# Sorting tokens by expert: 32 indirect stores of rows replaced by sorted token numbers and one indirect load per expert tile

## The chip, the cores and the metric

The kernel runs on one core of one Trainium2 chip. The metric is the device time of one execution in microseconds (us). Each time comes with the span of a profiled execution, which is the part of it that the profile covers.

## The reference

The model is a two-layer decoder on x of 8 x 256 tokens with 256 features: per layer an attention, a cross attention and a feed-forward, each added to x after a layer norm. Only the two feed-forwards matter here. Each is a mixture of 8 experts of which every token takes 2:

```python
x = x + _L0_ffn_ref(_layernorm(x, axis=-1), Wr, Wg, Wu, Wd)

def _L0_ffn_ref(x, Wr, Wg, Wu, Wd):
    probs = jax.nn.softmax(x @ Wr, axis=-1)
    topk_w, topk_idx = jax.lax.top_k(probs, K)            # K = 2 of E = 8
    topk_w = topk_w / jnp.sum(topk_w, axis=-1, keepdims=True)
    output = jnp.zeros_like(x)
    for i in range(E):
        sel = topk_idx == i
        w_i = jnp.sum(topk_w * sel.astype(x.dtype), axis=-1, keepdims=True)
        h = jax.nn.silu(x @ Wg[i]) * (x @ Wu[i])          # 256 -> 256
        output = output + w_i * (h @ Wd[i])
    return output
```

The feed-forward of the second layer has the same shape, with gelu in place of silu, a scaled router input and a scale per expert. Everything is float32.

## The kernel before

`program` runs six stages one after the other, with a barrier of all engines between them: gdn, xat0, ffn0, att1, xat1, ffn1. The tokens stay in `x_sb`, 16 tiles of 128 tokens. In the profile both feed-forwards carry the name ffn; ffn0 ("layer 0" in what follows) runs from about 3103 to 3367 us and ffn1 ("layer 1") from about 4259 to the end.

A feed-forward consists of four blocks, and each block ends with a barrier of all engines:

- `norm_rows` (L296): layer norm into `rows`, router products. SP issues the loads of all expert weights here (L303, the list `ahead`), and in layer 0, ahead of them, a fill of the whole DRAM tensor `sorted_x` with zeros (`rt_zero`, 4992 KB).
- `router` (L205): softmax and the rank of each expert for each token.
- `place` (L415): where each (token, slot) goes. Every token has two slots, so 4096 pairs are sorted by expert, with each expert's part rounded up to tiles of 128 rows: at most STILES = 39 tiles. DVE computes this as a chain in which every operation waits for the one before (`after`), with three small products on PE between. The results are `where` (the sorted place of each token and slot, int32), `owner` (the expert of each sorted tile) and `weight`. DVE waits for three constants from DRAM (L418 to L420, semaphore `loaded`) before L459.
- `sorted_experts` (L509): POOL issues 32 indirect stores (L516), each of which writes 128 rows of `rows` to the places `where` in `sorted_x`. SP waits for all of them (semaphore `spread`), then loads sorted tiles of 128 rows (L529) into NX = 6 buffers `xs`, the first six at once and each later one when PE has turned the tile that held its buffer. PE works on tile j in the order turn_x(j + 2) (L550), gate_up(j + 1) (L559), turn_h(j) (L568), down(j - 1) (L576), with ACT and DVE copying and multiplying between (L600, L606, L612; L630, L636). SP stores each result tile to `sorted_y` (L536). When all are stored POOL issues 32 indirect loads `yg` (L523), and DVE adds each, with its weight, to `x_sb` (L650).

Of the kernel before, what the change touches and what calls it, by code (L numbers as in the profile page):

```python
# [21 lines left out]
def bcast(ap, shape):  # L22
    return ap.broadcast_to(shape)
# [370 lines left out]
def place(nc, name, c, ins, rank, wc, where, weight, owner):  # L394

    with ExitStack() as ctx:
# [14 lines left out]
        past, owner_f = sb("past", [P, STILES, E]), sb("owner_f", [P, STILES])  # L411
        ps_c, ps_r = ps("ps_c", [P, E]), ps("ps_r", [P, TILES, E])
        loaded, tri_set, step, counted, ranked = sem("loaded"), sem("tri_set"), sem("step"), sem("counted"), sem("ranked")
        flat = lambda t: t[:, :, :].rearrange("p t e -> p (t e)")
        with nc.Block() as block:  # L415
            @block.sync
            def _(sp):
                sp.dma_start(steps[:, :], ins["rt_steps"].partition_broadcast(P)).then_inc(loaded, 16)  # L418
                sp.dma_start(upto[:, :, :], ins["rt_upto"].partition_broadcast(P)).then_inc(loaded, 16)
                sp.dma_start(tile_no[:, :], ins["rt_tile_no"].partition_broadcast(P)).then_inc(loaded, 16)  # L420

            @block.gpsimd
# [15 lines left out]

            @block.vector
            def _(dve):  # L440
# [16 lines left out]
                dve.wait_ge(loaded, 48)  # L457
# [15 lines left out]
                after(dve.tensor_reduce(where_f[:, :, :], part[:, :, :, :], AX.X, ALU.add))  # L473
                after(dve.tensor_copy(where[:, :, :], where_f[:, :, :]))
# [4 lines left out]
                after(dve.tensor_copy(owner[:, :], owner_f[:, :]))  # L479
                after(dve.tensor_tensor(wpart[:, :, :, :], is_k[:, :, :, :], bcast(wc[:, :, :].unsqueeze(1), [P, SLOTS, TILES, E]),  # L480
# [4 lines left out]
def sorted_experts(nc, name, c, x_sb, rows, where, weight, owner, wgu, wdn, w_loaded, filled, func, xs_d, ys_d):  # L485

    with ExitStack() as ctx:
# [13 lines left out]
        spread = sem("spread")  # L501
# [7 lines left out]
        with nc.Block() as block:  # L509
            @block.gpsimd  # L510
            def _(pool):
                if filled is not None:
                    pool.wait_ge(filled, 16)
                for t in range(TILES):
                    for k in range(SLOTS):
                        pool.indirect_dma_start(xs_d, bass.IndirectOffsetOnAxis(ap=where[:, k, t:t + 1], axis=0),  # L516
                                                rows[:, t, :], None).then_inc(spread, 16)
# [9 lines left out]
            def _(sp):  # L527
                def load(j):
                    sp.dma_start(xs[:, j % NX, :], xs_d[j * P:(j + 1) * P, :]).then_inc(xs_loaded[j % NX], 16)  # L529

                sp.wait_ge(spread, 16 * SLOTS * TILES)
                for j in range(NX):
                    load(j)
                for j in range(STILES):
                    sp.wait_ge(y_copied, j + 1)
                    sp.dma_start(ys_d[j * P:(j + 1) * P, :], y[:, j % 4, :]).then_inc(y_stored[j % 4], 16)  # L536
                    if j + NX < STILES:
                        sp.wait_ge(x_turned, j + 1)
                        load(j + NX)
# [115 lines left out]
def ffn(nc, name, c, x_sb, ins, layer, lists, fill):  # L655
    with ExitStack() as ctx:
# [2358 lines left out]
def program(nc, ins, out, phases=("gdn", "xat0", "ffn0", "att1", "xat1", "ffn1")):  # L3015
    with ExitStack() as ctx:
# [7 lines left out]
        lists = [nc.dram_tensor(n, (STILES * P, D), F32, kind="Internal").ap() for n in ("sorted_x", "sorted_y")]  # L3024
        stages = {"ffn0": lambda: ffn(nc, "ffn0", c, x_sb, ins, 0, lists, True),
# [4 lines left out]
                  "ffn1": lambda: ffn(nc, "ffn1", c, x_sb, ins, 1, lists, "ffn0" not in phases)}  # L3030
# [7 lines left out]
def laid_out(inputs):  # L3038
# [11 lines left out]
    o["rt_zero"] = np.zeros((P, D), np.float32)  # L3050
# [25 lines left out]
```

## Time and profile before

| | us |
|---|---|
| median of 3 runs | 4540.81 (4539.09 to 4543.63) |
| the profiled execution | 4538.11 |
| its span | 4536.4 |
| PE busy | 3689.1 (81% of the span) |
| DVE busy | 2974.7 (66%) |
| ACT busy | 1912.3 (42%) |
| POOL busy | 1303.3 (29%) |
| mean granted PE clock | 0.902 of full speed |

PE is the matrix engine, PEld its weight loads, DVE the vector engine, ACT the scalar engine, POOL the engine that issues the indirect DMAs, and SP the one that issues the others; SPq stands for SP's queue. The profile counts the issue of an indirect DMA as POOL's busy time, but not the transfer. The granted clock is told in parts of full speed: 1.00 is 2.4 GHz and 0.50 is 1.2 GHz.

### The profile page before, as it was taken

The numbers are of one execution on the slowest core, as the hardware profiler recorded it, in microseconds if no ns is written. First come the engines' busy times: TensorE is split into PE (matmuls) and PEld (weight loads), VectorE is DVE, ScalarE is ACT, GpSimd is POOL, SyncE is SP. The second block draws the span as 40 slices with busy tenths as digits, with TensorE's granted clock in tenths as the row PEclk, the third lists the DMA queues.
The fourth block names the chain that finished last, engine by engine and source line by source line (L and its number), as shares of the span: only waits on it lengthen the run. The fifth ranks groups of instructions, "written<-read, shape, count | busy, mean of one in ns | idle before, by whom it ended". The sixth has DMA issues, their size and how long they took to land. (4 is left out here: it accounts for less than half of the span.)

```text
span 4536.4 us, 79141 instructions
## 1 busy us (share of the span) xinstructions
PE 3689.1 (81%) x30462; PEld 2332.0 (51%) x30462; DVE 2974.7 (66%) x5420; ACT 1912.3 (42%) x3750; POOL 1303.3 (29%) x1273
## 2 busy tenths in 40 slices
PE   5999999929999999999879999994848995666454
PEld 3544444417777887777634444442423553444332
DVE  4799999965555555555567766764246876999612
ACT  3655555514444444444425555562213552222221
POOL 1344444445555555555300000002141000000022
PEclk8999999969999999999979989995868997888677
DMA  3555555544444444444243443323225311111123
GB/s 100 170 198 177 177 177 188 176 140 129 129 129 125 129 129 129 125 127 126 80 131 100 108 105 88 89 70 123 87 81 180 93 56 63 58 58 58 57 89 95
DMA packets 515051, 527.53 MB, mean 116 GB/s; under 512 B 291960, under 2 KB 431104, under 8 KB 494976
## 3 DMA queue, kind: packets, MB, share of 16 engines
q1 hardware_dynamic: 508544, 505.79, 36.3%
q0 software_dynamic: 6144, 16.79, 1.2%
q8 instruction: 241, 3.95, 0.4%
q14 instruction: 122, 1.00, 0.1%
HBM read 339.85 MB, written 187.31 MB: 116 GB/s over the span
## 5 line engine op out<-in xcount | busy, mean ns | idle before, releaser
L2252 ACT ACTIVATE xat_ex<-xat_SC 128x1024 f32<-128x1024 f32 (+1 forms) x416 | 426.0, 1024 | 391.0 <-PE xat_SC L2163 375.4
L1043 DVE SCALAR_TENSOR_TENSOR gdn_f_cv<-gdn_f_PJ,gdn_f_cw,gdn_f_cv 128x510 f32<-128x510 f32 (+2 forms) x768 | 523.7, 736 | 68.6 <-ACT gdn_f_cv L995 68.6
L931 PE MATMUL gdn_f_PJ<-gdn_f_wq,gdn_xnT 128*64 128x256 f32 x4096 | 485.6, 385 | 55.6 <-DVE gdn_f_cv L1043 34.5
L931 PEld LDWEIGHTS gdn_f_PJ<-gdn_f_wq,gdn_xnT 128*64 128x64 f32 x4096 | 277.6, 137 | 309.0 <-DVE gdn_f_cv L1043 101.7
L2312 DVE TENSOR_SCALAR xat_ex<-xat_ex,xat_high 128x1024 f32<-128x1024 f32 (+1 forms) x416 | 308.2, 750 | 154.3 <-ACT xat_ex L2252 151.8
L995 ACT ACTIVATE gdn_f_cv<-gdn_f_PJ,gdn_f_cw 128x512 f32<-128x512 f32 x256 | 175.6, 686 | 330.7 <-PE gdn_f_PJ L931 330.7
L2184 PE MATMUL xat_PV<-xat_ex,xat_vv 128*17 128x256 f32 (+1 forms) x3328 | 276.5, 406 | 26.6 <-DVE xat_ex L2312 26.6
L2163 PE MATMUL xat_SC<-xat_qst,xat_kst 96*128 96x256 bf16 (+1 forms) x1664 | 266.1, 285 | 30.5 <-DMA xat_kst<-xat_k_parts 30.2
L942 PE MATMUL gdn_f_ZB<-gdn_f_wz,gdn_xnT 128*128 128x512 f32 x512 | 253.9, 618 | 0.0
L1470 PE MATMUL gdn_m_bank<-gdn_m_wo,gdn_m_ogT 128*128 128x256 f32 x1024 | 251.5, 389 | 0.7 <-ACT gdn_m_ogT L1577 0.7
L2163 PEld LDWEIGHTS xat_SC<-xat_qst,xat_kst 96*128 96x128 bf16 (+1 forms) x1664 | 148.2, 102 | 198.6 <-issue 129.5
L1142 POOL TENSOR_TENSOR gdn_f_sq<-gdn_f_kqv 128x512 f32<-128x512 f32 x128 | 146.1, 1161 | 326.3 <-ACT gdn_f_kqv L1004 326.3
L2118 POOL TENSOR_TENSOR xat_rstd<-xat_mv,xat_eps_t 128x2 f32<-128x2 f32 x8 | 4.4, 548 | 811.5 <-DVE xat_mv L2362 811.5
L1470 PEld LDWEIGHTS gdn_m_bank<-gdn_m_wo,gdn_m_ogT 128*128 128x128 f32 x1024 | 186.5, 192 | 24.4 <-ACT gdn_m_ogT L1577 1.1
L1356 PE MATMUL gdn_m_bank<-gdn_m_kqv 128*128 128x256 f32 x512 | 134.0, 385 | 79.4 <-DMA gdn_m_kqv<-gdn_kqv_d 79.4
L630 DVE TENSOR_TENSOR ffn_ex_h<-ffn_ex_ps_gu,ffn_ex_act_g 128x256 f32<-128x256 f32 x78 | 33.1, 425 | 246.5 <-ACT ffn_ex_act_g L606 246.5
L2663 DVE TENSOR_REDUCE att_mx<-att_MB 128x2 f32<-128x512 f32 x256 | 173.1, 708 | 26.0 <-PE att_MB L2559 23.3
L2640 ACT ACTIVATE att_es<-att_SC 128x1024 f32<-128x1024 f32 x128 | 130.7, 1025 | 130.5 <-PE att_SC L2592 128.4
L1660 DVE TENSOR_TENSOR gdn_m_zk<-gdn_m_z,gdn_m_kdc 128x512 f32<-128x512 f32 x64 | 44.7, 698 | 212.5 <-ACT gdn_m_z L1556 212.5
L2843 PE MATMUL xat_TB<-ident,xat_att 128*128 128x128 f32 (+1 forms) x208 | 46.4, 374 | 160.9 <-DVE xat_att L2989 160.9
L2974 DVE MAX8 xat_top<-xat_work 128x8 f32<-128x1601 f32 x96 | 174.6, 1819 | 0.0
L1004 ACT ACTIVATE gdn_f_kqv<-gdn_f_cv 128x512 f32<-128x512 f32 x256 | 153.1, 631 | 48.6 <-DVE gdn_f_cv L1043 47.4
(366 smaller groups left out, 8378.3 us busy)
## 6 DMA issues: line engine op xcount, KB each, us to landing
gdn_kqv_d<-gdn_f_kqv SPq DMA_DIRECT2D x64, 1024.0 KB, 7.0
gdn_m_kqv<-gdn_kqv_d SPq DMA_DIRECT2D x64, 1024.0 KB, 5.2
xat_kst<-xat_k_parts SPq DMA_DIRECT2D x144, 256.0 KB, 4.9
gdn_sz_d<-gdn_f_sz SPq DMA_DIRECT2D x64, 512.0 KB, 3.6
gdn_m_gcb<-gdn_gc_rows SPq DMA_DIRECT2D x128, 256.0 KB, 4.2
gdn_m_sz<-gdn_sz_d SPq DMA_DIRECT2D x64, 512.0 KB, 3.3
xat_k_parts<-xat_parts SPq DMA_DIRECT2D x24, 768.0 KB, 3.6
gdn_f_wq<-in_gdn_wq SPq DMA_DIRECT2D x8, 1536.0 KB, 7.2
```

What stands on the lines that cost most here:

```text
L931: mm = pe.matmul(PJ[q % NPJ][64 * m:64 * m + 64, k, :], xnT[:, kt, t0:t0 + 64], wq[:, g % 2, kt, which, m * T:(m + 1) * T], start=(kt == 0 ...
L942: mm = pe.matmul(ZB[j % 2][:, :], xnT[:, kt, t0:t0 + P], wz[:, g % 2, kt, :], start=(kt == 0), stop=(kt == KT - 1))
L995: act.activation(cv[:, q % NPJ, :, :], PJ[q % NPJ][:, :, :], ACT.Copy, scale=cw[:, q // 32, q % 8, TAPS - 1:TAPS]).then_inc(tap3_done, 1)
L1004: act.activation(kqv[:, n % 2, :, e, :], cv[:, q % NPJ, :, :], ACT.Silu).then_inc(silu_done, 1)
L1043: ins_ = dve.scalar_tensor_tensor(out=cv[:, q % NPJ, :, s:T], in0=PJ[q % NPJ][:, :, 0:T - s], scalar=cw[:, g, e, j:j + 1], in1=cv[:, q % N ...
L1470: mm = pe.matmul(KS[:, cc * D:(cc + 1) * D], ogT[:, cc, u, :], wo[:, (i // B) % 2, u, :], start=(u == 0), stop=(u == VH - 1))
L2163: mm = pe.matmul(SC[g % 2][0:r, a, :], kst[:, s, k0:k0 + r], qst[:, s, hh, :], start=True, stop=True)
L2184: mm = pe.matmul(PV[quad // 2][a * 32:a * 32 + HD + 1, quad % 2 * T:(quad % 2 + 1) * T], vv[0:r, b % 2, j, hh, :], ex[0:r, g % NE_, a, :], ...
L2252: act.activation(ex[0:r, g % NE_, :, :], SC[g % 2][0:r, :, :], ACT.Exp, scale=0.25).then_inc(exped, 1)
L2312: dve.tensor_scalar(e, e, float(np.exp(-CLIP)), high[0:r, b, j:j + 1], ALU.max, ALU.min).then_inc(clipped, 1)
L2663: dve.tensor_reduce(mx[:, b % 2, t, a * NH + 2 * hp:a * NH + 2 * hp + 2], bank[:, :].rearrange("p (h t) -> p h t", h=2), AX.X, ALU.max).th ...
L2974: step(r, dve.max(top[:, t, r, :], left))
```

## The change

`place` now computes, besides `where`, its inverse: `token[p, j]`, the number of the token whose row stands in lane p of sorted tile j. For every (token, slot) DVE finds the tile (`tile_f`, by comparing `where_f` with the tile boundaries in `reached`) and the lane (`lane_f`). For each of the 32 columns of `where` it then writes two one-hot factors: `at_lane` (128 lanes x 128) and `at_tile` (128 x 39, multiplied by the token's number). PE adds up the 32 products `at_lane`^T `at_tile` in `ps_n`, four chunks of eight, each released by `found`. DVE casts the sum to `token`. Places that no token takes get number 0, so that their rows are those of token 0. The one-hot factors hold each place once, so the sums are exact.

In the same block SP loads two more constants (`rt_lane`, `rt_number`) and stores all normalised rows unsorted to DRAM (`rows_x`, 2048 KB). In `sorted_experts` POOL issues one indirect load of 128 rows per expert tile straight into `xs`, in place of the 32 indirect stores; SP's 39 loads and the wait for `spread` go, and so does the fill of layer 0. The store of results, the final gathers and the work of PE, ACT and DVE on each tile stay.

```diff
-def place(nc, name, c, ins, rank, wc, where, weight, owner):
+def place(nc, name, c, ins, rows, rank, wc, where, weight, owner, token, rows_d):
...
+                sp.dma_start(lane[:, :], ins["rt_lane"].partition_broadcast(P)).then_inc(loaded, 16)
+                sp.dma_start(number[:, :], ins["rt_number"]).then_inc(loaded, 16)
+                sp.dma_start(rows_d.rearrange("(t p) d -> p t d", p=P), rows[:, :, :]).then_inc(rows_stored, 16)
+                sp.wait_ge(rows_stored, 16)
...
+                pool.memset(reached[:, :, :, STILES], 0.0).then_inc(past_set, 1)
...
+                for n in range(SLOTS * 2):
+                    k, h = n // 2, n % 2
+                    pe.wait_ge(found, n + 1)
+                    for t in range(h * HALF, (h + 1) * HALF):
+                        mm = pe.matmul(ps_n[:, :], at_lane[:, k, t, :], at_tile[:, k, t, :],
+                                       start=(n == 0 and t == 0), stop=(n == SLOTS * 2 - 1 and t == TILES - 1))
+                mm.then_inc(token_done, 1)
...
-                dve.wait_ge(loaded, 48)
+                dve.wait_ge(loaded, 80)
...
+                after(dve.scalar_tensor_tensor(out=reached[:, :, :, 0:STILES].rearrange("p k t j -> p (k t) j"),
+                                               in0=bcast(tile_no[:, :].unsqueeze(1), [P, SLOTS * TILES, STILES]),
+                                               scalar=float(P),
+                                               in1=bcast(where_f[:, :, :].rearrange("p k t -> p (k t)").unsqueeze(2),
+                                                         [P, SLOTS * TILES, STILES]), op0=ALU.mult, op1=ALU.is_le))
+                after(dve.tensor_reduce(tile_f[:, :, :], reached[:, :, :, 0:STILES], AX.X, ALU.add))
+                after(dve.scalar_tensor_tensor(out=lane_f[:, :, :], in0=tile_f[:, :, :], scalar=-float(P),
+                                               in1=where_f[:, :, :], op0=ALU.mult, op1=ALU.add))
+                dve.wait_ge(past_set, 1)
+                for k in range(SLOTS):
+                    for h in range(2):
+                        t = slice(h * HALF, (h + 1) * HALF)
+                        after(dve.tensor_tensor(at_tile[:, k, t, :], reached[:, k, t, 0:STILES], reached[:, k, t, 1:STILES + 1],
+                                                ALU.subtract))
+                        dve.tensor_tensor(at_lane[:, k, t, :], bcast(lane_f[:, k, t].unsqueeze(2), [P, HALF, P]),
+                                          bcast(lane[:, :].unsqueeze(1), [P, HALF, P]), ALU.is_equal)
+                        dve.tensor_tensor(at_tile[:, k, t, :], at_tile[:, k, t, :],
+                                          bcast(number[:, t].unsqueeze(2), [P, HALF, STILES]), ALU.mult).then_inc(found, 1)
                 after(dve.tensor_copy(where[:, :, :], where_f[:, :, :]))
...
+                dve.wait_ge(token_done, 1)
+                after(dve.tensor_copy(token[:, :], ps_n[:, :]))
...
-                if filled is not None:
-                    pool.wait_ge(filled, 16)
-                for t in range(TILES):
-                    for k in range(SLOTS):
-                        pool.indirect_dma_start(xs_d, bass.IndirectOffsetOnAxis(ap=where[:, k, t:t + 1], axis=0),
-                                                rows[:, t, :], None).then_inc(spread, 16)
+                for j in range(STILES):
+                    if j >= NX:
+                        pool.wait_ge(x_turned, j - NX + 1)
+                    pool.indirect_dma_start(xs[:, j % NX, :], None, rows_d,
+                                            bass.IndirectOffsetOnAxis(ap=token[:, j:j + 1], axis=0)).then_inc(xs_loaded[j % NX], 16)
...
-                def load(j):
-                    sp.dma_start(xs[:, j % NX, :], xs_d[j * P:(j + 1) * P, :]).then_inc(xs_loaded[j % NX], 16)
-
-                sp.wait_ge(spread, 16 * SLOTS * TILES)
-                for j in range(NX):
-                    load(j)
                 for j in range(STILES):
                     sp.wait_ge(y_copied, j + 1)
                     sp.dma_start(ys_d[j * P:(j + 1) * P, :], y[:, j % 4, :]).then_inc(y_stored[j % 4], 16)
-                    if j + NX < STILES:
-                        sp.wait_ge(x_turned, j + 1)
-                        load(j + NX)
...
-        filled = c["sem"](f"{name}_filled") if fill else None
-        xs_d, ys_d = lists
+        token = sb("token", [P, STILES], I32)
+        rows_d, ys_d = lists
         ahead = []
-        if fill:
-            zeros = bcast(ins["rt_zero"].unsqueeze(1), [P, STILES, D])
-            ahead.append((xs_d.rearrange("(j p) d -> p j d", p=P), zeros, filled))
...
+    o["rt_lane"] = (np.arange(P) - P).astype(np.float32)
+    o["rt_number"] = (P * np.arange(TILES)[None, :] + np.arange(P)[:, None]).astype(np.float32)
```

## Rows read from the trace of the kernel before

**Rows 1.** The first line of the page: the span.

```profile
span 4536.4 us, 79141 instructions
```

**Rows 2.** Stretches: us; PE, PEld, DVE, ACT, POOL busy (x instructions); clock; DMA share; GB/s.

```profile
3143.00:3150.00 7.00, 0.90 (x4) 0.61 (x3) 5.04 (x17) 0.00 (x0) 0.00 (x0) 0.50 0.01 2
...
4311.00:4352.00 41.00, 0.00 (x0) 0.00 (x0) 0.00 (x0) 0.00 (x0) 30.80 (x32) 0.50 0.28 99
...
4360.00:4470.00 110.00, 110.00 (x435) 67.23 (x434) 30.58 (x72) 37.33 (x110) 0.00 (x0) 1.00 0.27 81
```

**Rows 3.** Timeline, `place`'s end to the experts: start, us, engine, line [idle before].

```profile
3149.26 0.42 DVE L482 TENSOR_REDUCE ffn_weight<-ffn_pl_wpart 128x32 f32<-128x256 f32 x1
...
3195.04 1.23 PE L550 MATMUL ffn_ex_ps_x<-ident,ffn_ex_xs 128*128 128x128 f32 x4 [51.13 <-DMA ffn_ex_xs<-sorted_x]
...
4310.16 0.42 DVE L482 TENSOR_REDUCE ffn_weight<-ffn_pl_wpart 128x32 f32<-128x256 f32 x1
4311.75 1.15 POOL L516 DMA_INDIRECT sorted_x<-ffn_rows,ffn_where  x1 [10.19 <-POOLq L415]
...
4351.15 0.96 POOL L516 DMA_INDIRECT sorted_x<-ffn_rows,ffn_where  x1 [0.30 <-issue]
4353.56 2.70 SPq L529 DMA_DIRECT2D ffn_ex_xs<-sorted_x  x6
...
4355.61 1.28 PE L550 MATMUL ffn_ex_ps_x<-ident,ffn_ex_xs 128*128 128x128 f32 x4 [51.01 <-DMA ffn_ex_xs<-sorted_x]
...
4356.97 3.72 PE L559 MATMUL ffn_ex_ps_gu<-ffn_wgu,ffn_ex_xT 128*128 x4
```

**Rows 4.** Timeline, layer 1: the first final gathers and their first use.

```profile
4479.51 0.99 POOL L523 DMA_INDIRECT ffn_ex_yg<-sorted_y,ffn_where  x1 [127.40 <-DMA sorted_y<-ffn_ex_y]
4480.80 0.96 POOL L523 DMA_INDIRECT ffn_ex_yg<-sorted_y,ffn_where  x1 [0.30 <-issue]
...
4482.34 0.49 DVE L650 SCALAR_TENSOR_TENSOR x_sb<-ffn_ex_yg,ffn_weight,x_sb 128x256 f32<-128x256 f32 x1 [5.40 <-DMA ffn_ex_yg<-sorted_y,ffn_where]
```

**Rows 5.** DMA issues: count, KB each, median us from issue to landing.

```profile
ffn_ex_xs<-sorted_x SPq DMA_DIRECT2D x78, 128.0 KB, 2.2
...
sorted_x<-in_rt_zero SPq DMA_DIRECT2D x1, 4992.0 KB, 20.3
...
ffn_ex_yg<-sorted_y,ffn_where POOLq DMA_INDIRECT x64, 2.7
```

**Rows 6.** Timeline, start of `place` in layer 1: constants and their first use.

```profile
4301.36 0.44 SPq L419 DMA_DIRECT2D ffn_pl_upto<-in_rt_upto  x1
...
4301.85 0.43 SPq L420 DMA_DIRECT2D ffn_pl_tile_no<-in_rt_tile_no  x1
...
4305.03 0.29 DVE L459 TENSOR_TENSOR ffn_pl_full<-ffn_pl_ps_c,ffn_pl_steps 128x128 f32<-128x128 f32 x1 [1.80 <-DMA ffn_pl_tile_no<-in_rt_tile_no]
```

**Rows 7.** Timeline, layer 1: DVE instructions that show a price.

```profile
4292.66 1.23 DVE L254 TENSOR_TENSOR ffn_rt_ge<-ffn_rt_p 128x1024 f32<-128x1024 f32 x1 [0.38 <-ACT ffn_rt_p L226]
...
4297.70 1.22 DVE L258 TENSOR_REDUCE ffn_rank<-ffn_rt_ge 128x128 f32<-128x1024 f32 x1
...
4308.02 0.18 DVE L474 CAST ffn_where<-ffn_pl_where_f 128x32 int32<-128x32 f32 x1
4308.23 0.48 DVE L475 TENSOR_TENSOR ffn_pl_past<-ffn_pl_ends,ffn_pl_tile_no 128x312 f32<-128x312 f32 x1
```

**Rows 8.** Timeline, weight loads of small products: 64 columns, then 8.

```profile
20.39 3.53 PEld L164 LDWEIGHTS gdn_ln_ps_e<-gdn_ln_w,gdn_xnT 128*128 128x128 f32 x16
...
4283.82 2.68 PEld L357 LDWEIGHTS ffn_ln_ps_e<-ffn_ln_w,ffn_ln_xT 128*128 128x128 f32 x12
```

**Rows 9.** Busy time by stretches: PE in `norm_rows`, then as the experts begin.

```profile
4269.00:4279.00 10.00, 10.00 (x53) 10.00 (x53) 3.18 (x10) 7.24 (x29) 0.13 (x1) 0.50 1.01 391
...
4359.00:4360.00 1.00, 1.00 (x3) 0.40 (x2) 0.00 (x0) 0.00 (x0) 0.00 (x0) 0.50 0.00 0
...
4361.00:4362.00 1.00, 1.00 (x3) 0.38 (x2) 0.42 (x1) 0.38 (x2) 0.00 (x0) 1.00 0.00 0
```

More of the change, by code:

```diff
@@ L411, in place @@
         past, owner_f = sb("past", [P, STILES, E]), sb("owner_f", [P, STILES])
+        lane, number = sb("lane", [P, P]), sb("number", [P, TILES])
+        reached, tile_f = sb("reached", [P, SLOTS, TILES, STILES + 1]), sb("tile_f", [P, SLOTS, TILES])
+        lane_f = sb("lane_f", [P, SLOTS, TILES])
+        at_lane, at_tile = sb("at_lane", [P, SLOTS, TILES, P]), sb("at_tile", [P, SLOTS, TILES, STILES])
         ps_c, ps_r = ps("ps_c", [P, E]), ps("ps_r", [P, TILES, E])
+        ps_n = ps("ps_n", [P, STILES])
+        HALF = TILES // 2
+        found, token_done, past_set, rows_stored = sem("found"), sem("token_done"), sem("past_set"), sem("rows_stored")
         loaded, tri_set, step, counted, ranked = sem("loaded"), sem("tri_set"), sem("step"), sem("counted"), sem("ranked")
@@ L482, in _, with sorted_experts @@
                 after(dve.tensor_reduce(weight[:, :, :], wpart[:, :, :, :], AX.X, ALU.add))
-def sorted_experts(nc, name, c, x_sb, rows, where, weight, owner, wgu, wdn, w_loaded, filled, func, xs_d, ys_d):
+def sorted_experts(nc, name, c, x_sb, where, weight, owner, token, wgu, wdn, w_loaded, func, rows_d, ys_d):
     with ExitStack() as ctx:
@@ L500, in sorted_experts @@
         ps_o = [ps(f"ps_o{k}", [P, 512]) for k in range(2)]
-        spread = sem("spread")
         xs_loaded = [sem(f"xs_loaded{k}") for k in range(NX)]
@@ L652, in _, with ffn @@
                 dve.wait_ge(x_added, SLOTS * TILES)
-def ffn(nc, name, c, x_sb, ins, layer, lists, fill):
+def ffn(nc, name, c, x_sb, ins, layer, lists):
     with ExitStack() as ctx:
@@ L680, in ffn @@
             router(nc, name + "_rt", c, logits, wc, rank, ssq=ssq, expert_scale=ins["L1_es"])
-        place(nc, name + "_pl", c, ins, rank, wc, where, weight, owner)
-        sorted_experts(nc, name + "_ex", c, x_sb, rows, where, weight, owner, wgu, wdn, w_loaded, filled,
-                       ACT.Gelu_apprx_tanh if layer else ACT.Silu, xs_d, ys_d)
+        place(nc, name + "_pl", c, ins, rows, rank, wc, where, weight, owner, token, rows_d)
+        sorted_experts(nc, name + "_ex", c, x_sb, where, weight, owner, token, wgu, wdn, w_loaded,
+                       ACT.Gelu_apprx_tanh if layer else ACT.Silu, rows_d, ys_d)
 HV, HK, DH = 32, 16, 128
@@ L3023, in program @@
             load_x(nc, ins["x"], x_sb, sem)
-        lists = [nc.dram_tensor(n, (STILES * P, D), F32, kind="Internal").ap() for n in ("sorted_x", "sorted_y")]
-        stages = {"ffn0": lambda: ffn(nc, "ffn0", c, x_sb, ins, 0, lists, True),
+        lists = [nc.dram_tensor(n, (r * P, D), F32, kind="Internal").ap() for n, r in (("rows_x", TILES), ("sorted_y", STILES))]
+        stages = {"ffn0": lambda: ffn(nc, "ffn0", c, x_sb, ins, 0, lists),
                   "gdn": lambda: gdn(nc, "gdn", c, x_sb, ins),
@@ L3029, in program @@
                   "xat1": lambda: xattn1(nc, "xat1", c, x_sb, ins),
-                  "ffn1": lambda: ffn(nc, "ffn1", c, x_sb, ins, 1, lists, "ffn0" not in phases)}
+                  "ffn1": lambda: ffn(nc, "ffn1", c, x_sb, ins, 1, lists)}
         for ph in phases:
@@ L3049, in laid_out @@
     o["rt_tile_no"] = np.arange(STILES).astype(np.float32)
-    o["rt_zero"] = np.zeros((P, D), np.float32)
+    o["rt_lane"] = (np.arange(P) - P).astype(np.float32)
+    o["rt_number"] = (P * np.arange(TILES)[None, :] + np.arange(P)[:, None]).astype(np.float32)
     o["L0_Wr"] = rows(a["L0_ffn_Wr"])
```

## The prediction

> **What bounds the kernel now.** The change touches only the two feed-forward layers, so I read no whole-kernel share. I read first the busy time by stretches, to see which stretch of a layer has which engine working; then the timeline from the last instruction of `place` to the first of the experts, to see what ends each wait; then the DMA issues with their time to landing; then single instructions for prices. The stretches [rows 2] show two kinds of time. From 4311 to 4352 us PE, DVE and ACT do nothing and POOL alone is busy: it issues the 32 indirect stores. From 4360 to 4470 PE is busy all of the time at full clock, and 72 DVE instructions (two per expert tile) make it 36 tiles in 110 us, 3.06 us a tile: the experts are bound by PE. The timeline [rows 3] gives the first kind exactly. In layer 1 `place` ends at 4310.16 + 0.42 = 4310.58. POOL starts its first store at 4311.75 and its last at 4351.15, 39.40 us for 31 steps, 1.27 us each. The loads of the sorted rows leave SP at 4353.56, once the last store has landed, and PE turns the first tile at 4355.61: 45.0 us after the end of `place`, in which nothing is computed. In layer 0 the same wait runs from 3149.68 to 3195.04, 45.4 us. Mean 45.2; this is what the change attacks, twice.
>
> **What is removed.** The 32 stores with the wait for the last landing, and the 39 plain loads from SP. What takes their place on the path is short: POOL still comes out of the block end 1.17 us after `place` [rows 3], and issues a gather of 128 rows. The same form exists already, L523 [rows 4]: it starts at 4479.51, its data is used at 4482.34, 2.83 us later, and the next is issued 1.29 us after it. The first indirect DMA after the block end takes 1.15 us on POOL [rows 3] where a later one takes 0.99 [rows 4], so I add 0.2. First tile turned: 1.17 + 2.83 + 0.2 = 4.2 us after `place`. The second tile follows 1.4 us behind the first, because POOL issues one gather at a time; from first turn to first gate product it is 1.36 us now [rows 3] and will be 1.4 + 0.5 (one turn at the low clock) = 1.9, so +0.6. After that the loads are hidden: POOL needs 1.29 us for one tile, PE 3.06, with six buffers. New on POOL's queue are the waits for x_turned. Behind them stand only the next loads, and after all of them the final gathers, which wait for the last stored output anyway. The landing of a gather (2.7 us [rows 5]) against that of a plain load (2.2) is 0.5 us and within six buffers' cover; without buffers it would cost 0.5 x 39 = 20 us a layer. Gain of this part: 45.2 - 4.2 - 0.6 = 40.4 us a layer.
>
> **What is added: the loads of constants.** DVE stands still for 1.80 us in `place` until the third constant has landed [rows 6]: this DMA ends a wait. The change waits for five. The issues are 0.49 us apart, so the fifth lands 1.0 us later at an equal landing time. Landing differs by size: bounds 0.5 and 2.0, I take 0.9, near the bare spacing. The store of all normalised rows (2 MB) goes out behind them. The 4992 KB fill landed in 20.3 us [rows 5], so 2048 KB need about 8.3, about 12 us into a `place` that now lasts over 25: hidden, and only the block end and nobody on SP's queue stands behind it. If `place` were over at once it would cost those 8 us.
>
> **What is added: DVE.** I count from 4308.02, the start of the int cast of `where` [rows 7]; before, 2.56 us remain from there to 4310.58. An elementwise operation of 1024 elements takes 1.23 us and one of 312 takes 0.48 [rows 7], so 1.05 ns per further element. `reached` (1248 elements): 1.23 + 224 x 1.05 ns = 1.47. The reduction of 1248 the same, 1.46. `lane_f` (32) 0.18. With 0.03 to 0.04 behind each, DVE is at 3.2 us. A chunk is 0.48 + 0.04 + 1.23 + 0.48 = 2.23 us, so `found` comes at 5.4, 7.7, 9.9 and 12.1. The rest up to the wait for `token_done` (where, past, owner: 0.18 + 0.48 + 0.48 + 0.18 + 0.18 and gaps) ends at 13.8.
>
> **What is added: PE.** 32 products, each in two passes (the last six products of `norm_rows` are 12 instructions [rows 8]), so 64 pairs of a 128-column weight load and a 39-column pass. The trace has no 39-column product, but one on each side: with 8 columns 12 weight loads take 2.68 us, 0.22 each; with 64 columns 16 take 3.53 us, also 0.22 [rows 8]. Both are set by the weight load, so 39 columns cost 0.22 too: a chunk is 3.5 us, longer than DVE's 2.23, and PE is the bound. 5.5 + 64 x 0.22 = 19.6, and 19.8 with the last pass. DVE's 6 us wait there is new; behind it stand the cast of `token` (0.2) and the two operations for `weight` (0.42 each), so `place` ends at 20.9 instead of 2.56: +18.4. Bounds: a gate product of 512 columns takes 3.72 / 4 = 0.93 us at the low clock [rows 3], so a pass of 39 columns 0.07; if it did not overlap with the weight load, +4.5 us; if the clock were full from the first product, DVE's last chunk plus 16 passes at half of 0.22 would end it at 14.0, -5.8 us. `norm_rows` is the nearest row: the same engine and operands in the same layer, PE busy without a break from 4269 to 4279 at a granted clock of 0.50, which is 1.2 GHz [rows 9]. I take the low clock.
>
> The Trainium skill, TensorE: Matmul & The Clock Gate, Part 1, says that the throttled clock is the default and sustained matmul activity releases it. The ten busy microseconds at 0.50 disagree with that; the experts agree with it, where the clock stands at 0.50 at 4359 and at 1.00 at 4361 [rows 9], five microseconds after PE's first work. By the rule the time would come out as in the second case below.
>
> **At nothing.** Layer 0's fill disappears. It landed 20.3 us after its issue [rows 5], over 25 us ahead of the first store. The weights behind it were there by 3143 (DMA share 0.01 from then on [rows 2]) and are first used at 3195, in the new order at about 3174. The POOL memset of 32 elements per lane runs while POOL idles for 10 us [rows 3]; uncovered, some 0.3 us.
>
> **Sum.** A layer: -40.4 + 18.4 + 0.9 = -21.1 us; two: -42.2. From the profiled execution's 4538.1 (span 4536.4 [rows 1], 1.7 around it) that gives 4495.9. The median of the runs is 2.7 above that execution, 4540.8, so the forecast for the median is 4498.6.
>
> **The cases.**
> 1. Forecast, PE at the low clock through the products: 4498.6. Chance 0.70.
> 2. The clock rises during the products. In the experts it took about 5 us of work [rows 3, 9]. Then 22 of the 64 passes are slow; the rest run at 0.11 behind DVE's chunks and end near 15.1 instead of 19.8, 4.7 us a layer, and up to 2 us more a layer if it still holds as the experts begin. 4498.6 - 9.4 = 4489, down to 4485. For it: the experts' rise. Against it: `norm_rows`, whose products look most like these. 0.15.
> 3. Products dearer than 0.22 (no overlap of the weight load), or the constants landing late: +4.5 and +1.1 a layer at most, 4499 to 4510. Against it: equal cadence at 8 and at 64 columns. 0.11.
> 4. Slower than before: gathers in the expert loop run one at a time, each paying issue and landing, 1.29 + 2.7 = 4.0 us against PE's 3.06, so 0.93 x 39 = 36 us a layer and 2 x (36 - 21) = +30: 4571. It decides from 0.54 us a tile, a period above 3.6 us. Against it: gathers L523 leave every 1.29 us or less though each lands after 2.7 [rows 4, 5], so they overlap. 0.03.
> 5. The change does not do what it says: the first tile still waits for all six first loads or for the store of rows. Five more gathers at 1.27 are 6.3 us a layer, 12.7 in all: 4511. PE waits for one buffer's own semaphore, so this is unlikely. 0.01.
>
> **Range and chances.** 4484 to 4511: from case 2 with the clock kept, to case 3 with both its bounds (4510) and case 5's 4511. What can be told from no change is 0.2%, 9 us. Faster by more: 0.96. Within: 0.01. Slower: 0.03.
>
> **What would show it.** The wait from the end of `place` to the first turn: 4 us, not 45. `place` longer by 19 us, with 64 passes 0.22 us apart, granted clock 0.50, and DVE idle about 6 us ahead of the cast of `token`. The first constant-dependent DVE operation idle 2.7 us instead of 1.8. The experts still at 3.06 us a tile, with PE busy throughout. Wrong if PE shows waits for gathers inside the expert loop, if a chunk of products takes much more or less than 3.5 us, or if the block end of `place` waits for the store of rows.

## The result and the profile after

The median after is 4498.29 us (4494.12 to 4502.96, 4 runs) beside 4542.22 (4539.09 to 4544.67, 4 runs) of the kernel before in the same session: ratio 0.9904, 95% interval 0.9887 to 0.9921, 43.9 us less. The forecast was 4498.6. The profiled execution took 4494.12; the first line of its page, as [rows 1]:

```profile
span 4492.4 us, 79378 instructions
```

The whole difference of the spans is 44.0 us, but single executions also differ by some us in stages that the change doesn't touch. So I measure each feed-forward by itself: from SP's load of the router weights (L299) to SP's first load of the next stage or, in layer 1, to the store of the output. The timeline of SP after the change:

```profile
3104.89 0.35 SPq L299 DMA_DIRECT2D ffn_ln_w<-in_L_Wr  x1
...
3347.80 0.33 SPq L1837 DMA_DIRECT2D att_pp_w<-in_a_q  x1
...
4236.98 0.34 SPq L299 DMA_DIRECT2D ffn_ln_w<-in_L_Wr  x1
...
4484.11 0.39 SPq L78 DMA_DIRECT2D out<-x_sb  x1
```

Layer 0 is 242.9 us long and layer 1 247.1; the same points are 263.6 and 268.0 us apart before. So the change takes 20.7 and 20.9 us from the layers, forecast 21.1 each. The rest of the 44.0 lies in the untouched stages: the time ahead of layer 0 is 1.0 longer, that between the layers 3.3 shorter. Over all kernels below the same two stretches went from 3103.8 to 3113.0 and from 889.2 to 893.3 us, so every "per layer" figure that follows is this length less that of the kernel after the change, and medians of whole runs are trusted to a few us only. Each length comes from one profiled execution. How far two equal layers can differ shows below, where a layer that an edit doesn't touch is 0.6 us longer; smaller differences aren't told apart.

The timeline after, from the constants of `place` in layer 1 to the first expert tile (as [rows 3], [rows 6] and [rows 7]):

```profile
4283.06 0.29 DVE L478 TENSOR_TENSOR ffn_pl_full<-ffn_pl_ps_c,ffn_pl_steps 128x128 f32<-128x128 f32 x1 [2.91 <-DMA ffn_pl_number<-in_rt_number]
...
4286.05 1.46 DVE L493 SCALAR_TENSOR_TENSOR ffn_pl_reached<-ffn_pl_tile_no,ffn_pl_where_f 128x1248 f32<-128x1248 f32 x1
4287.54 1.45 DVE L498 TENSOR_REDUCE ffn_pl_tile_f<-ffn_pl_reached 128x32 f32<-128x1248 f32 x1
...
4289.77 1.23 DVE L507 TENSOR_TENSOR ffn_pl_at_lane<-ffn_pl_lane_f,ffn_pl_lane 128x1024 f32<-128x1024 f32 x1
4290.91 0.48 DVE L509 TENSOR_TENSOR ffn_pl_at_tile<-ffn_pl_at_tile,ffn_pl_number 128x312 f32<-128x312 f32 x1
...
4291.44 13.73 PEld L454 LDWEIGHTS ffn_pl_ps_n<-ffn_pl_at_tile,ffn_pl_at_lane 128*128 128x128 f32 x64 [10.21 <-DVE ffn_pl_at_tile L509]
4291.44 13.87 PE L454 MATMUL ffn_pl_ps_n<-ffn_pl_at_tile,ffn_pl_at_lane 128*128 128x39 f32 x64 [9.92 <-DVE ffn_pl_at_tile L509]
...
4292.96 0.48 DVE L509 TENSOR_TENSOR ffn_pl_at_tile<-ffn_pl_at_tile,ffn_pl_number 128x312 f32<-128x312 f32 x1
...
4305.42 0.20 DVE L518 CAST ffn_token<-ffn_pl_ps_n 128x39 int32<-128x39 f32 x1 [6.34 <-PE ffn_pl_ps_n L454]
...
4306.12 0.42 DVE L521 TENSOR_REDUCE ffn_weight<-ffn_pl_wpart 128x32 f32<-128x256 f32 x1
4307.68 1.12 POOL L553 DMA_INDIRECT ffn_ex_xs<-rows_x,ffn_token  x1 [29.07 <-POOLq L422]
4309.10 0.95 POOL L553 DMA_INDIRECT ffn_ex_xs<-rows_x,ffn_token  x1 [0.30 <-issue]
...
4310.79 0.66 PE L578 MATMUL ffn_ex_ps_x<-ident,ffn_ex_xs 128*128 128x128 f32 x2 [5.47 <-DMA ffn_ex_xs<-rows_x,ffn_token]
...
4311.85 0.69 PE L578 MATMUL ffn_ex_ps_x<-ident,ffn_ex_xs 128*128 128x128 f32 x2 [0.41 <-DMA ffn_ex_xs<-rows_x,ffn_token]
...
4312.64 3.78 PE L587 MATMUL ffn_ex_ps_gu<-ffn_wgu,ffn_ex_xT 128*128 x4
```

`place` ends at 4306.54 and the first tile is turned at 4310.79: 4.25 us in place of 45.0 (layer 0: 4.42). The 64 passes of the one-hot products stand in one group of 13.87 us, and DVE waits 6.34 us for them ahead of the cast of `token`.

The busy time by stretches after (columns as in [rows 2]): the products, the loop of the experts in both layers, and the last microsecond at the low clock with the one behind it.

```profile
4291.00:4305.00 14.00, 13.56 (x64) 13.56 (x64) 7.85 (x15) 0.00 (x0) 0.00 (x0) 0.50 0.00 0
3190.00:3280.00 90.00, 90.00 (x360) 55.69 (x359) 25.51 (x60) 30.58 (x90) 25.58 (x28) 1.00 0.29 85
4330.00:4420.00 90.00, 90.00 (x359) 55.59 (x358) 25.51 (x60) 30.58 (x90) 24.60 (x26) 1.00 0.28 82
...
4316.00:4317.00 1.00, 1.00 (x4) 0.76 (x3) 0.13 (x1) 0.50 (x2) 0.70 (x2) 0.50 0.17 66
4317.00:4318.00 1.00, 1.00 (x3) 0.38 (x2) 0.29 (x1) 0.25 (x1) 0.69 (x2) 0.96 0.46 131
```

PE is at work for all of 90 us in both loops, so no gather is waited for there. 60 DVE instructions, two per tile, are 30 tiles in 90 us, 3.0 us a tile. (The 3.06 of the prediction counts whole instructions in a stretch of 110 us. From result copy to result copy, 15 tiles further on, it is 45.3 us before and after, 3.02 a tile.) The DMA issues after (as [rows 5]):

```profile
rows_x<-ffn_rows SPq DMA_DIRECT2D x2, 2048.0 KB, 7.8
ffn_ex_xs<-rows_x,ffn_token POOLq DMA_INDIRECT x78, 2.7
```

### The profile page after: what moved, and what is told of

Same layout as the page of the kernel before. It is cut to its first block and busy times, and to the rows that moved or that the text cites. A ratio compares the mean times of both kernels' runs of the same rounds, so it can differ in the third digit from the quotient of the medians.

```text
span 4492.4 us, 79378 instructions
## 1 busy us (share of the span) xinstructions
PE 3715.3 (83%) x30590; PEld 2357.4 (52%) x30590; DVE 2998.5 (67%) x5452; ACT 1911.7 (43%) x3750; POOL 1317.3 (29%) x1289
## 5 line engine op out<-in xcount | busy, mean ns | idle before, releaser
L1349 POOL TENSOR_TENSOR gdn_m_oss<-gdn_m_oss,gdn_EQ 128x4 f32<-128x4 f32 x128 | 26.1, 204 | 500.4 <-ACT gdn_m_junk L1594 500.4
```

## The experiments

The label of each expectation is that of the kernel. Diffs are against the kernel after the change if nothing else is said. The measured lengths:

| kernel | median us (range) | ratio to before (95%) | layer 0, layer 1 against after |
|---|---|---|---|
| after | 4498.29 (4494.12 to 4502.96) | 0.9904 (0.9887 to 0.9921) | 0 |
| added half alone | 4580.25 (4578.44 to 4581.94) | 1.0084 (1.0067 to 1.0101) | +40.5, +41.2 |
| products doubled | 4524.78 (4522.01 to 4526.43) | 0.9959 (0.9945 to 0.9973) | +14.2, +13.9 |
| wide products ahead | 4499.52 (4493.17 to 4505.59) | 0.9906 (0.9889 to 0.9922) | +1.0, -3.0 |
| gathers one at a time | 4518.76 (4508.67 to 4535.29) | 0.9953 (0.9938 to 0.9969) | +16.7, +9.3 |
| fill kept | 4497.62 (4496.62 to 4499.43) | 0.9900 (0.9883 to 0.9916) | +0.6, +0.6 |
| order | 4495.72 (4491.03 to 4498.14) | 0.9891 (0.9875 to 0.9908) | -2.8, -2.6 |
| bf16 | 4487.44 (4486.26 to 4493.83) | 0.9876 (0.9859 to 0.9892) | -5.4, -5.6 |
| bf16 and order | 4488.83 (4480.03 to 4492.33) | 0.9875 (0.9855 to 0.9895) | -6.4, -6.3 |
| fewer DVE operations | 4484.81 (4479.64 to 4491.03) | 0.9876 (0.9853 to 0.9899) | -8.0, -8.5 |
| the same, PE kept at work | 4486.19 (4481.55 to 4488.30) | 0.9881 (0.9860 to 0.9901) | -10.0, -10.3 |

**The added half alone.** `place` computes `token` as after; stores, loads and fill are those of before, and `token` isn't used.

```diff
-                for j in range(STILES):
-                    if j >= NX:
-                        pool.wait_ge(x_turned, j - NX + 1)
-                    pool.indirect_dma_start(xs[:, j % NX, :], None, rows_d, ...)
+                for t in range(TILES):
+                    for k in range(SLOTS):
+                        pool.indirect_dma_start(xs_d, bass.IndirectOffsetOnAxis(ap=where[:, k, t:t + 1], axis=0),
+                                                rows[:, t, :], None).then_inc(spread, 16)
```

> The added half of the change without the removed half: place computes the token numbers, loads the two constants and stores the rows, but the experts are fed by the 32 indirect stores and the 39 plain loads as before, with the fill of layer 0. If the gain is the store wait alone and the added half costs what the changed kernel's trace shows (17.9 us of longer place and 1.2 us of longer constant wait a layer), this is before + 38 = 4580 us, and the wait from the end of place to the first turn is 45 us again. If part of the gain came from elsewhere (the experts' loads leaving SP, the missing fill, the rows written in another place), the time is clearly off 4580, by that part.

Against before its layers are 19.8 and 20.4 us longer, and the ratio to before is 1.0084. The timeline of this kernel in layer 1:

```profile
4350.08 0.42 DVE L521 TENSOR_REDUCE ffn_weight<-ffn_pl_wpart 128x32 f32<-128x256 f32 x1
4351.66 1.15 POOL L555 DMA_INDIRECT sorted_x<-ffn_rows,ffn_where  x1 [29.93 <-POOLq L422]
...
4395.65 1.09 PE L589 MATMUL ffn_ex_ps_x<-ident,ffn_ex_xs 128*128 128x128 f32 x4 [46.37 <-DMA ffn_ex_xs<-sorted_x]
```

From the end of `place`, 4350.50, to the first turn are 45.2 us again. So the two halves add up about as the sum took them: adding costs 19.8 and 20.4 a layer (forecast 18.4 + 0.9 = 19.3), and what the loads take away is 40.5 and 41.2 a layer, the difference of this kernel to the one after the change (forecast 40.4). Each is somewhat larger than forecast, by up to 1.1 us; for that I have no row.

**The products doubled.** Each one-hot product runs twice, the first time into a second PSUM tile.

```diff
+                        for to in (ps_n2, ps_n):
-                        mm = pe.matmul(ps_n[:, :], at_lane[:, k, t, :], at_tile[:, k, t, :],
+                            mm = pe.matmul(to[:, :], at_lane[:, k, t, :], at_tile[:, k, t, :],
...
```

> Every one-hot product is made twice, the second time into a PSUM tile that nobody reads: 64 more passes a layer. If PE is the bound of the product stretch, at 0.215 us a pass, place grows by 13.7 us a layer: changed kernel + 27.5 = 4526. If DVE were the bound, only the last chunk's extra 16 passes would show, 3.4 us a layer: 4505. If twice the work raised the clock inside the stretch, the granted clock would show 1.00 before its end and the growth would be under 10 us a layer.

Timeline of this kernel, layer 0, and the busy time of the stretch:

```profile
3153.89 27.53 PE L456 MATMUL ffn_pl_ps_n<-ffn_pl_at_tile,ffn_pl_at_lane 128*128 128x39 f32 x128 [10.14 <-DVE ffn_pl_at_tile L511]
...
3181.52 0.20 DVE L520 CAST ffn_token<-ffn_pl_ps_n 128x39 int32<-128x39 f32 x1 [20.00 <-PE ffn_pl_ps_n L456]
```

```profile
3155.00:3181.00 26.00, 26.00 (x123) 26.00 (x124) 6.32 (x13) 0.00 (x0) 0.00 (x0) 0.50 0.00 1
```

64 more passes cost 13.66 us more in the trace (0.213 each, although PE now works for 27.5 us without a break), and DVE's wait grows from 6.3 to 20.0: every microsecond of these products is on the path. The clock stays at 0.50 over twice the work.

**Wide products ahead.** Between the products of `rank` and the first one-hot product, PE, idle there, runs 14 products of 512 columns whose result isn't used.

```diff
+                for n in range(14):
+                    pe.matmul(ps_w[:, :], c["ones"][:, :], rows[:, 2 * (n % 8):2 * (n % 8) + 2, :].rearrange("p t d -> p (t d)"),
+                              start=True, stop=True)
```

> 14 products of 512 columns, results unread, fill PE's 10 us of idle time in place ahead of the first one-hot product. Theory of the prediction (the narrow products only keep the clock they find, and the wide ones raise it as the first gate products do): the granted clock is 1.00 when the one-hot products begin, a pass takes about 0.11 us, PE keeps up with DVE and place ends about 5.8 us a layer earlier: 4498 - 11.6 = 4486. Rival: the one-hot products let the clock fall again, or set their own pace whatever the clock (a pass stays at 0.21): then the time stays at 4498 or is up to 2 us longer if the wide products run over the first chunk.

Busy time by stretches of this kernel, layer 0:

```profile
3155.00:3156.00 1.00, 1.00 (x4) 0.51 (x3) 0.96 (x2) 0.00 (x0) 0.00 (x0) 1.00 0.00 0
3163.00:3164.00 1.00, 1.00 (x12) 1.00 (x11) 0.93 (x4) 0.00 (x0) 0.00 (x0) 1.00 0.00 0
3164.00:3165.00 1.00, 1.00 (x7) 1.00 (x7) 0.70 (x3) 0.00 (x0) 0.00 (x0) 0.50 0.00 0
...
4302.00:4304.00 2.00, 2.00 (x21) 2.00 (x20) 1.97 (x4) 0.00 (x0) 0.00 (x0) 1.00 0.00 0
```

and its timeline:

```profile
3146.79 13.96 PE L452 MATMUL ffn_pl_ps_w<-ffn_rows,ones 128*128 128x512 f32 x28
...
3160.59 10.59 PE L458 MATMUL ffn_pl_ps_n<-ffn_pl_at_tile,ffn_pl_at_lane 128*128 128x39 f32 x64
...
4301.48 8.25 PE L458 MATMUL ffn_pl_ps_n<-ffn_pl_at_tile,ffn_pl_at_lane 128*128 128x39 f32 x64
```

At 1.00 twenty weight loads take 2.00 us, 0.10 each: half of 0.215, so these passes do scale with the clock. But it falls while they run. In layer 0 it is at 0.50 from 3164, some 3.5 us after the last wide product, with PE busy all the while; in layer 1 it falls at about 4307.5, 6 us after the last wide product. The 64 passes take 10.6 and 8.25 us instead of 13.87. The wide ones also ran over the first chunks: they ended at 3160.6, where the first chunk had been ready at 3157.1 (4301.5 against 4299.1 in layer 1), which eats all of the gain in layer 0. This edit doesn't show in the median. Both theories were half right: the clock was up when the one-hot products began and halved their passes, and it fell while PE was 100% busy with them.

**Gathers one at a time.** POOL waits for each gather to land before it issues the next.

```diff
                     pool.indirect_dma_start(xs[:, j % NX, :], None, rows_d, ...)
+                    pool.wait_ge(xs_loaded[j % NX], 16 * (j // NX + 1))
```

> POOL waits for each gathered tile to land before it issues the next: the fourth case of the prediction, made on purpose. As that case was priced (issue 1.29 plus landing 2.7, 4.0 us a tile against PE's 3.02) the time is 4498 + 2 x 36 = 4570 and PE waits in every tile. Rival: the 2.7 us are counted from the start of the issue, so that a gather alone has a period of about 3.0 us: then PE's 3.02 still covers it, and only the first tiles come later (the second by 1.7 us, the third by up to 3.4): 4500 to 4506.

Timeline of POOL in this kernel, layer 0:

```profile
3185.61 0.94 POOL L553 DMA_INDIRECT ffn_ex_xs<-rows_x,ffn_token  x1 [2.03 <-DMA ffn_ex_xs<-rows_x,ffn_token]
3188.61 0.94 POOL L553 DMA_INDIRECT ffn_ex_xs<-rows_x,ffn_token  x1 [2.05 <-DMA ffn_ex_xs<-rows_x,ffn_token]
...
3204.37 0.94 POOL L553 DMA_INDIRECT ffn_ex_xs<-rows_x,ffn_token  x1 [2.08 <-DMA ffn_ex_xs<-rows_x,ffn_token]
3208.99 0.94 POOL L553 DMA_INDIRECT ffn_ex_xs<-rows_x,ffn_token  x1 [3.68 <-DMA ffn_ex_xs<-rows_x,ffn_token]
...
3226.77 0.94 POOL L553 DMA_INDIRECT ffn_ex_xs<-rows_x,ffn_token  x1 [2.07 <-DMA ffn_ex_xs<-rows_x,ffn_token]
3231.90 0.94 POOL L553 DMA_INDIRECT ffn_ex_xs<-rows_x,ffn_token  x1 [4.18 <-DMA ffn_ex_xs<-rows_x,ffn_token]
```

and PE's waits in it from 3172 to 3350 (us in total, times, longest):

```profile
PE ffn_ex_ps_x L579 <- DMA ffn_ex_xs<-rows_x,ffn_token: 12.3, 7, 5.6
```

beside the same in the kernel after the change from 3170 to 3350, and one microsecond of the busy time of this kernel:

```profile
PE ffn_ex_ps_x L578 <- DMA ffn_ex_xs<-rows_x,ffn_token: 6.2, 2, 5.6
...
3257.00:3258.00 1.00, 1.00 (x3) 0.48 (x2) 0.00 (x0) 0.00 (x0) 0.00 (x0) 0.50 0.21 74
```

Neither 4570 nor 4500 to 4506 came. The price of the rival was wrong: a gather alone mostly has a period of 3.0 us, not 4.0, as the 2.7 us to the landing run from the start of the issue and hold its 0.94. That is just PE's pace. What costs time here are single gathers that land late: periods of 4.62 and 5.13 us stand in the fence, and from the first gather to the last the mean period is 3.36 us in layer 0 and 3.08 in layer 1. In layer 0 PE's idle time also has a second price: behind the gather that was awaited until 3255.17 the granted clock is 0.50 for about 3.4 us. After the change up to six loads are in flight, and PE waits for the first two tiles alone; if single loads land late there too, the buffers cover them. So overlap is worth 9 to 17 us a layer, not 36, and the kernel is still faster than before.

**Fill kept.** The fill of `sorted_x` goes out again in layer 0; nobody reads it.

```diff
+        if layer == 0:
+            zeros = bcast(ins["rt_zero"].unsqueeze(1), [P, STILES, D])
+            ahead.append((xs_d.rearrange("(j p) d -> p j d", p=P), zeros, c["sem"](f"{name}_filled")))
```

> The changed kernel with the fill of layer 0 put back (4992 KB of zeros to a DRAM tensor that nobody reads, ahead of the weights on SP's queue). The prediction costs its absence at nothing, since weights and constants have landed long before their use: 4498, and the start of the one-hot products after the start of the layer as in the changed kernel. If the fill did cost something, its upper bound is the 20.3 us to its landing.

The layer with the fill and the one without are both 0.6 us longer than in the kernel after the change: the fill costs nothing that can be told from the spread, as the prediction had it.

**Order.** The two operations for `weight` go ahead of the wait for `token_done`, and the two new constants get a semaphore of their own, waited for just before the one-hot factors.

```diff
-                dve.wait_ge(token_done, 1)
-                after(dve.tensor_copy(token[:, :], ps_n[:, :]))
                 after(dve.tensor_tensor(wpart[:, :, :, :], ...))
                 after(dve.tensor_reduce(weight[:, :, :], wpart[:, :, :, :], AX.X, ALU.add))
+                dve.wait_ge(token_done, 1)
+                after(dve.tensor_copy(token[:, :], ps_n[:, :]))
...
-                dve.wait_ge(loaded, 80)
+                dve.wait_ge(loaded, 48)
...
+                dve.wait_ge(late, 32)
```

> Two waits of place that PE's product stretch can cover: the two operations for weight go ahead of DVE's wait for the products (it waits 6.3 us there), and the two new constants get a semaphore of their own that DVE waits for only ahead of the one-hot factors. If both are on the path as the prediction has them, place is 0.9 + 1.2 us shorter a layer: 4498 - 4.2 = 4494. If the constant wait is set by something other than the number of loads, only the 0.9 shows: 4496.

Timeline of this kernel, layer 1:

```profile
4288.58 0.29 DVE L479 TENSOR_TENSOR ffn_pl_full<-ffn_pl_ps_c,ffn_pl_steps 128x128 f32<-128x128 f32 x1 [1.84 <-DMA ffn_pl_tile_no<-in_rt_tile_no]
...
4310.95 0.20 DVE L523 CAST ffn_token<-ffn_pl_ps_n 128x39 int32<-128x39 f32 x1 [5.43 <-PE ffn_pl_ps_n L455]
```

The wait for constants is 1.84 us again (before: 1.80, [rows 6]), and the 0.9 us of `weight` now lie inside the wait for PE (5.43 instead of 6.34). The two make 2.0 of the 2.7 us measured; I have no row for the other 0.7, which is about what equal layers differ by.

**bf16.** One-hot factors in bf16, so that each product is one pass. A number up to 2047 isn't exact in bf16, so it is split into 128t and p, both exact, in 2 x 39 columns.

```diff
-                        mm = pe.matmul(ps_n[:, :], at_lane[:, k, t, :], at_tile[:, k, t, :],
+                        mm = pe.matmul(ps_n[:, :, :].rearrange("p s j -> p (s j)"), at_lane[:, k, t, :],
+                                       at_part[:, k, t, :, :].rearrange("p s j -> p (s j)"),
...
```

> One-hot factors in bf16, each product one pass instead of two, the token's number split in two exact bf16 parts (78 columns instead of 39). If PE's weight loads are what place waits for (a pass 0.215 us, 64 of them), 32 passes of 0.11 us end behind DVE's last chunk, and DVE is the bound: its chunks grow from 2.05 to about 2.35 us, the last is found 12.5 us after the start of the chain and place ends at 15.6 instead of 20.5: -4.9 us a layer, 4488. If a pass costs the same whatever the type, 32 x 0.215 = 6.9 us still lies below DVE's pace and the time is the same 4488 or 1 us more; the two are told apart by the pace of the weight loads in the trace. If PE were not the bound, the time would be 4500, for DVE's added operations.

Timeline of this kernel, the last two chunks of layer 1:

```profile
4302.02 0.70 PE L456 MATMUL ffn_pl_ps_n<-ffn_pl_at_part,ffn_pl_at_lane 128*128 128x78 bf16 x8 [1.64 <-DVE ffn_pl_at_part L514]
...
4304.36 0.70 PE L456 MATMUL ffn_pl_ps_n<-ffn_pl_at_part,ffn_pl_at_lane 128*128 128x78 bf16 x8 [1.64 <-DVE ffn_pl_at_part L514]
...
4305.89 0.20 DVE L523 COPY ffn_pl_token_f<-ffn_pl_ps_n 128x39 f32<-128x39 f32 x1
```

A chunk is 0.70 us on PE instead of 3.5, and the bound has moved to DVE, one chunk in 2.34 us. DVE no longer waits for PE at the end. That is why 11 us less of PE work bring 5.4 and 5.6 us a layer.

**bf16 and order** (both diffs together):

> Both edits together. The constant wait is worth 1.2 us a layer here too, but with PE no longer the bound DVE does not wait for the products, so that moving the operations for weight brings nothing: 4488 - 2.4 = 4486. If the gains simply added, it would be 4484.

0.9 and 0.7 us a layer more, 1.2 expected. The move of `weight` should bring nothing here, since no wait is left that it could hide in; what is left is the semaphore for the constants.

**Fewer DVE operations.** On top of the last kernel: the products take `reached` itself (1 for every tile up to the one meant), so they give sums over tiles, of which one difference on 128x39 is taken at the end instead of one on 128x312 in every chunk. The lane is `where` & 127 instead of the reduction of 1248 elements.

```diff
-                        after(dve.tensor_tensor(at_tile[:, k, t, :], reached[:, k, t, 0:STILES], reached[:, k, t, 1:STILES + 1],
-                                                ALU.subtract))
...
-                after(dve.tensor_reduce(tile_f[:, :, :], reached[:, :, :, 0:STILES], AX.X, ALU.add))
+                after(dve.tensor_scalar(lane_i[:, :, :], where[:, :, :], P - 1, None, ALU.bitwise_and))
...
+                after(dve.tensor_tensor(token[:, :], token_g[:, 0:STILES], token_g[:, 1:STILES + 1], ALU.subtract))
```

> The bf16 products with both reorderings, and less on DVE's chain, which is then the bound of place: the products use the cumulative comparison directly and the difference of neighbouring tiles is taken once, on the 128 x 39 sum (four operations of 0.39 us go, one of 0.23 comes), and the lane comes from the low seven bits of the place instead of a reduction over 1248 elements (1.72 us go, 0.44 come). If DVE is the bound, a layer is 2.6 us shorter than with e_bf16_order: 234 and 238 us, 4483 in all. If PE or a transfer had become the bound, less than 1 us.

Chunks follow each other in 1.82 us, and the layers are 1.7 and 2.2 us shorter than in the last kernel, 2.6 expected.

**The same, PE kept at work.** On top of it, two wide products after the one-hot ones and four at the start of the experts, while PE waits for the first tile; their results aren't used.

```diff
                 mm.then_inc(token_done, 1)
+                for n in range(2):
+                    pe.matmul(ps_w[:, :], c["ones"][:, :], rows[:, 2 * n:2 * n + 2, :].rearrange("p t d -> p (t d)"),
+                              start=True, stop=True)
...
                 pe.wait_ge(w_loaded, 32 * E)
+                for n in range(4):
+                    pe.matmul(ps_gu[1][:, :], c["ident"][:, :], wgu[:, n, 0, :], start=True, stop=True)
                 turn_x(0)
```

> e_lean with wide products, results unread, on PE where it would idle: two after the one-hot products, four at the start of the experts while the first gather is under way. In the changed kernel the first gate products run at the low clock (3.8 us for four passes against 1.9). If the wide products raise the clock before the first tile has landed, and it holds, a layer is about 2 us shorter than e_lean's: 4479. If the clock has not risen by then or falls in the gap between the blocks, there is no gain, and if the four wide products take longer than the gather's latency (they need 3.4 us at the low clock against 4.0), a loss of up to 1 us a layer.

Timeline of this kernel, layer 1:

```profile
4296.65 3.67 PE L620 MATMUL ffn_ex_ps_gu<-ffn_wgu,ident 128*128 128x512 f32 x8 [0.30 <-PEq L426]
...
4300.24 0.44 PE L588 MATMUL ffn_ex_ps_x<-ident,ffn_ex_xs 128*128 128x128 f32 x2
...
4302.22 1.98 PE L597 MATMUL ffn_ex_ps_gu<-ffn_wgu,ffn_ex_xT 128*128 x4 [0.32 <-issue]
```

The first gate products take 1.98 us instead of 3.78, so the clock is up when the experts begin. It rises at about 4296.6, 0.2 us after the two wide products of `place` end. These two have a price as well: they run until 4296.35, while DVE is done at 4294.98, and POOL's first gather starts 2.29 us after DVE's last operation instead of 1.14 (2.39 instead of 1.27 in layer 0). So about 1.1 us a layer of what the clock brings is given back at the block's end. The expectation priced the four at the start of the experts too low: at 0.50 the two of `place` took 3.76 us, so four would take 7.5 and not 3.4; here they ran at 1.00, in 3.67. The layers are 2.0 and 1.8 us shorter than in the last kernel, 10.0 and 10.3 shorter than after the change. The medians of the last two kernels (4484.8 and 4486.2) don't tell them apart, because the untouched stages vary by as much. They are 13.5 and 12.1 us below the kernel after the change in the medians, 16.6 and 20.3 us in the two layers together; both beat it and the kernel before.

## Why the prediction was right, point by point

- **The wait for the stores.** 45.2 became 4.2 in the forecast, 4.42 and 4.25 in the trace. The second tile costs +0.5 us in layer 1 (1.85 from first turn to first gate product, before 1.36) for +0.6. POOL is free 1.14 us after `place`, the first issue takes 1.12, the second gather follows 1.42 behind. In layer 0 the second tile costs +0.7 (2.18, before 1.50). The gain of 40.4 is 40.3 in the trace of layer 1, and 40.5 and 41.2 by the kernel with the added half alone.
- **Constants.** Forecast +0.9. Measured 2.91 - 1.80 = +1.1, a little more: the fifth load leaves 0.94 us behind the third, as forecast (1.0), and is used 0.2 us later after its issue.
- **DVE.** 1.46 and 1.45 us for the two operations of 1248 elements, forecast 1.47 and 1.46. A chunk has a period of 2.05, not 2.23: the three operations overlap by about 0.1 us each where they don't wait for each other (L509 starts at 4290.91, before L507's end at 4289.77 + 1.23 = 4291.00). This step missed by 0.18 a chunk and cost nothing, since PE was the bound.
- **PE.** 64 passes in 13.87 us, 0.217 each, forecast 0.22 from the cadence at 8 and at 64 columns [rows 8]. That reading has a gap: it takes both rows at one clock. The busy time by stretches of the kernel before gives 1.00 for the time of the 64-column row (20 to 24 us) and 0.50 for that of the 8-column row. The same 64-column products go on to 35 us, and in these two lines they run at two paces under one clock:

```profile
31.00:32.00 1.00, 1.00 (x6) 1.00 (x6) 0.00 (x0) 0.46 (x1) 0.00 (x0) 1.00 0.00 0
...
33.00:34.00 1.00, 1.00 (x12) 1.00 (x11) 0.42 (x1) 0.00 (x0) 0.00 (x0) 1.00 0.00 0
```

The first record of the clock in this trace comes at 32.4 us. I take it that the clock was 0.50 until then and that the 1.00 ahead of it stands for nothing measured; then both rows of [rows 8] are at the low clock and the reading holds. The two paces are all that speaks for it. `place` ends 20.49 us after the reference point (4306.54 - 4286.05), forecast 20.9: +17.9 instead of +18.4. The doubled products show that this is the part that sets the end.
- **Sum.** In layer 1: 17.9 + 1.1 - 40.8 + 0.5, and 0.4 more for the experts, for which the forecast had nothing: from the first gate product to the last copied result they take 120.0 us, before 119.5. From the first gate product the clock is up after 4.4 us (4312.64 to 4317.0), before after 3.5 (4356.97 to 4360.5). Together -20.9. In layer 0 the same terms are 17.9 + 1.3 - 40.9 + 0.7 + 0.2 = -20.8, measured -20.7. The errors of single terms nearly cancel: -0.5 for `place`, +0.2 and +0.4 for the constants, +0.4 and +0.2 for the experts. That the median agrees to 0.3 us is luck as well: the forecast put 42.2 us under a median before of 4540.8, and measured were 43.9 under one of 4542.2. The two layers hold 41.6 of the 44.0 us between the profiled executions; the untouched stages moved by the other 2.3.
- **Case 2, the clock rises** (0.15). It didn't: 0.50 over all of the products. The reason given, that `norm_rows` looks most alike, held. The run with wide products shows more: at full clock the passes do take half, as the case priced them, but in both layers the clock fell while they ran. The Trainium skill, TensorE: Matmul & The Clock Gate, Part 1, has the throttle released by sustained matmul activity; that agrees with the 14 products of 512 columns (0.50 at first, 1.00 by 3155), and not with the doubled one-hot products, 27.5 us at 0.50 with PE busy throughout.
- **Case 3, dearer products or late constants** (0.11). Of +4.5 nothing came, of +1.1 about 0.2.
- **Case 4, gathers one at a time** (0.03). They overlap: PE waits for none in the loop. Its price was wrong: the period was put together as issue plus landing, 4.0, but the landing is counted from the start of the issue, so it is mostly 3.0, and the forced case gave 4518.8 and not 4571. Even this mechanism, forced, doesn't end on the slower side; for that the period would have to be 3.6 us in every tile, and 3.0 is what most have.
- **Case 5** (0.01). The first tile is turned before the fourth gather is issued (4310.79 against 4311.61), and `place` doesn't wait for the store of rows: that landed in 7.8 us, by about 4289.
- **At nothing.** The fill: shown by putting it back. The memset took 0.17 us on an idle POOL. The experts' first tiles, which the forecast took as unchanged but for the second gather, cost 0.2 and 0.4 us (see the sum).

## What to carry to other kernels

A run of indirect stores that must all land before the first tile can start costs the issue of every one of them; inverting the permutation on chip and gathering tile by tile leaves one issue and one landing on the path. The price is the inverse itself, and it should be built so that no engine is left waiting: here the fp32 one-hot products cost 13.9 us where bf16 ones cost less than DVE's time for their factors. When a median agrees with a forecast, compare stage by stage all the same: untouched stages moved by more than several of the terms.

## What the runs showed of the hardware that was not expected

- A busy PE doesn't mean a full clock. 27.5 us of back-to-back fp32 passes of 39 columns stayed at 0.50, and in the run with wide products the clock fell from 1.00 to 0.50 in the middle of such passes. In both kernels with added products of 512 columns the clock rose during them or within 0.3 us of their end. They aren't the only ones: in the kernel before, PE is busy from 18.9 us on with fp32 passes of 64 and 128 columns, and the pace of one and the same product doubles between 32 and 33 us. What sets 39-column passes apart from these isn't shown.
- An fp32 product with few columns costs its two weight loads: 0.22 us a pass at 0.50 with 39 columns as with 8, and with 64 if the clock there was 0.50 (see above, PE), and 0.10 at 1.00 with 39. In bf16 eight products of 78 columns take 0.70 us at the low clock, 0.09 each, a fifth of an fp32 product's two passes.
- Most gathers of 128 rows land 2.7 us after the start of their issue, but some land up to 2.1 us later (a period of 5.13 us against 3.0).
